# Splitting weight tiles on VectorE in halves throughout, in a four-layer transformer kernel

## The chip, the cores and the metric

One Trainium2 chip, eight cores, the same program on each: core c works on batch rows 2c and 2c+1 (128 tokens) and shares nothing with the others. The metric is the device time of the slowest core in microseconds (us), the median of several executions.

## The reference

Four layers, each an attention (or a mixing) with a gated residual and a feed-forward part with a gated residual, over `x` of 16 x 64 x 512 with a context of the same shape. In short:

```python
# layer 0: latents attend to context and latents; 32 heads of 128, 4 key/value heads; then an int8-like gated MLP
q, k, v = z @ Wq, concat(ctx, z) @ Wk, concat(ctx, z) @ Wv
x = x + tanh(g_xattn[0]) * (softmax(q k^T * scale) v) @ Wo
x = x + tanh(g_ffn[0]) * quantized_mlp(layernorm(x))
# layer 1: 32 heads, 8 key/value heads, rotary positions and a mask over the context; then a base matmul with 8 routed low-rank experts
# layer 2: 16 heads of 96, 4 key/value heads; then a base matmul with top-2 low-rank experts and a bias
# layer 3: autocorrelation of z and ctx by Fourier transforms, top-8 lags per channel, softmax, shifted sum; then a gated MLP of 1376
```

All in float32; z is the layer norm of x.

## The kernel before

**Splitting.** Each matmul with weights is made of three passes over reduced-precision operands (float32r): high x high, high x low, low x high. So each weight tile (128 partitions x 2048 columns of float32, some smaller) is loaded by a DMA into one of seven `raw` buffers, and then split into one of four `split` buffers: ScalarE copies it into the high part (step `HI`), VectorE subtracts that copy from the raw tile and writes the low part (step `LO`, function `split_lo`, L1203). There are 65 tiles. A split may be one operation over the whole tile or two over half of it each.

**Order.** Every engine's instructions follow one list of steps, written out by hand as text for each stage: `START`, `LAYER0`, `FEED0`, `LAYER1`, `FEED1`, `LAYER2`, `FEED2`, `MIX`, `FEED3`. Each engine does its own part of each step in the order of the list and waits on semaphores for what other engines make. In the text a step such as `SCORES:0:1` is layer 0, head group 1. A group of four heads goes through `QUERIES` (matmul with the group's weight tile), in layer 1 `QROPE` (rotary: VectorE multiplies, L1283 to L1285, GpSimd adds the halves, L1568), `QTURN` (transpose through bank t; then scaled into QT, by VectorE in layers 0 and 2, L1313), `SCORES` (matmul; then VectorE's row minimum into `bias`, L1322; then ScalarE's exponentials with their sums), `SCALE` (VectorE's reciprocal, L1331; then GpSimd's multiplication of the probabilities, L1584), `PTURN` (transpose through bank p), `PV` (matmul into bank v; ScalarE writes its high part, VectorE its low part, L1338), and `WO` (matmul with the output tile into bank o). `OUT` adds the layer's result to x (L1197). `WARM` steps are matmuls on the identity with no result. `KROPE` and `KTURN` are the same for keys. In the mixing stage, `MIX3` multiplies spectra on VectorE (L1511) and `RESULT3` transforms back and adds to x (L1517).

**Splits in the list.** The words `hi`, `lo`, `HI`, `LO` name no tile. `plan()` keeps one queue of halves for each of the two kinds and resolves a word when it comes to it:

```python
kind, i, h = queue[0]
own = [(kind, i, n) for n in range(h, 2 if whole else h + 1)]
free = i < SPLIT_SLOTS or last_use[tiles[i - SPLIT_SLOTS][0]] in used
if kind == "HI" and not free or kind == "LO" and any(("HI",) + w[1:] not in used for w in own):
    assert before is None
    return
steps.append((kind, i, 2) if len(own) == 2 else own[0])
```

`whole` is true for `HI` and `LO`. So `LO` takes both halves of the next tile in one operation if none of it is split yet, one half if the first is already done, and nothing if ScalarE's part isn't yet in the list. `lo` takes one half, or nothing. What a step needs and isn't split yet is split just ahead of it. The list has 71 `LO` and 64 `lo` words before; 31 `LO` words take a whole tile, 16 one half and 24 nothing.

**Waits around a split.** `split_lo` waits for ScalarE's `HI` of the same half. A tile's next load into its raw buffer waits for the last `LO` of the tile seven before. ScalarE's `HI` waits for the load and for TensorE's last use of the tile four before. Most weight matmuls wait for `HI` at their start and for `LO` before their last pass; `WO` and `DOWN3` wait for `LO` at their start.

Of the kernel before, what the change touches and what calls it, by code (L numbers as in the profile page):

```python
# [295 lines left out]
LAYER0 = """QUERIES:0:0 QUERIES:0:1 QTURN:0:0 HI hi LO KEYS:0:0 hi hi hi LO KEYS:0:1 QTURN:0:1 hi HI lo QUERIES:0:2 SCORES:0:0 lo
    QUERIES:0:3 LO hi LO SCORES:0:1 QTURN:0:2 SCALE:0:0 SCALE:0:1 LO QUERIES:0:4 PTURN:0:0 lo hi hi HI hi SCORES:0:2 QTURN:0:3 lo lo
    LO HI HI HI hi PV:0:0 QUERIES:0:5 PTURN:0:1 hi SCORES:0:3 SCALE:0:2 HI hi HI QTURN:0:4 MASK LO QUERIES:0:6 PV:0:1 PTURN:0:2 HI  # L300
    SCORES:0:4 SCALE:0:3 hi LO QTURN:0:5 lo HI WO:0:0 WO:0:1 PV:0:2 LO lo PTURN:0:3 hi HI SCALE:0:4 SCORES:0:5 WO:0:2 LO PV:0:3
    PTURN:0:4 lo lo LO HI HOT QTURN:0:6 lo QUERIES:0:7 PV:0:4 HI SCALE:0:5 lo SCORES:0:6 QTURN:0:7 LO SCALE:0:6 HI hi KEYS:1:0 GATES
    PTURN:0:5 SCORES:0:7 hi LO lo hi SCALE:0:7 WO:0:3 PV:0:5 hi lo HI hi ROPE KROPE:0 PTURN:0:6 LO WO:0:4 HI PV:0:6 PTURN:0:7 lo LO
    LO WO:0:5 LO LO lo hi lo PV:0:7 HI LO hi lo WO:0:6 hi hi hi lo hi HI HI lo HI HI LO HI HI WO:0:7 OUT:0"""
FEED0 = """LN:f0 VALUES:1:0 QUANT0 HI KTURN:0 lo lo hi lo HI LO VALUES:1:1 QTURN0:0 QTURN0:1 WARM:p:2:105 GATE0 KEYS:1:1 hi QUANT0I hi
    KROPE:1 QTURN0:2 lo HI DOWN0 WARM:p:15:104 LO"""
LAYER1 = """LN:a1 TURN:a1 LO QUERIES:1:0 HI HI KTURN:1 BLANK QROPE:0 LO hi QROPE:1 HI LO hi QUERIES:1:1 HI hi QTURN:1:0 QUERIES:1:2
    SCORES:1:0 hi QUERIES:1:3 QROPE:2 QTURN:1:1 hi LO HI HI SCALE:1:0 HI lo QUERIES:1:4 QTURN:1:2 HI hi QROPE:3 LO PTURN:1:0
    SCORES:1:1 SCORES:1:2 HI QUERIES:1:5 QROPE:4 LO HI HI hi SCALE:1:1 QTURN:1:3 QROPE:5 lo SCALE:1:2 HI PV:1:0 QUERIES:1:6 lo
    QTURN:1:4 PTURN:1:1 QROPE:6 lo hi HI hi SCORES:1:3 LO QTURN:1:5 PV:1:1 WO:1:0 hi HI PTURN:1:2 SCORES:1:4 SCALE:1:3 QUERIES:1:7  # L310
    QTURN:1:6 hi LO QROPE:7 lo HI LO hi PV:1:2 SCALE:1:4 PTURN:1:3 SCORES:1:5 hi SCALE:1:5 WO:1:1 lo PV:1:3 HI lo lo WO:1:2
    PTURN:1:4 lo HI SCORES:1:6 SCALE:1:6 lo hi PV:1:4 QTURN:1:7 hi PTURN:1:5 HI lo WO:1:3 SCORES:1:7 LO lo lo PV:1:5 PTURN:1:6 hi
    SCALE:1:7 HI WO:1:4 PV:1:6 PTURN:1:7 hi LO hi WO:1:5 lo PV:1:7 LO lo HI hi LO LO LO LO hi WO:1:6 LO WO:1:7 OUT:1 LO"""
FEED1 = """LN:f1 TURN:f1 WARM:v:7:106 LO LO LO MEAN1 HI hi LO LORA1 ROUTE1 SCORE1 COEF1 BASE1 HTURN1 BASE1LO lo UP1 HI lo WARM:v:13:107 hi
    hi ADD1 HI"""
LAYER2 = """LN:a2 TURN:a2 LO hi SPREAD:a2 hi QUERIES:2:0 HI VALUES:2:0 KEYS:2:0 KEYS:2:1 LO hi LO HI QTURN:2:0 hi VALUES:2:1 hi hi lo
    QUERIES:2:1 hi LO SCORES:2:0 LO QTURN:2:1 QUERIES:2:2 HI SCALE:2:0 SCORES:2:1 QTURN:2:2 PTURN:2:0 SCALE:2:1 QUERIES:2:3 LO
    PV:2:0 PTURN:2:1 hi SCORES:2:2 lo QTURN:2:3 lo lo SCALE:2:2 lo PV:2:1 LO hi HI lo WO:2:0 SCORES:2:3 SCALE:2:3 PTURN:2:2 WO:2:1
    hi LO PV:2:2 PTURN:2:3 lo HI hi LO HI PV:2:3 HI LO lo lo WO:2:2 HI WO:2:3 LO LO hi OUT:2"""
# [1434 lines left out]
```

## Time and profile before

| | |
|---|---|
| time, median of 3 runs | 322.14 us (320.45 to 332.55) |
| profiled execution | 322.0 us |
| its span, slowest core | 320.2 us (cores: 316.7 to 320.2 us) |
| TensorE busy | 295.4 us, 92% |
| VectorE busy | 246.1 us, 77%, of it splits 147.3 us in 99 operations |
| ScalarE busy | 205.3 us, 64% |
| GpSimd busy | 65.8 us, 21% |
| HBM read | 67.47 MB |

The profile is of one execution. Its page and timelines are of core 6, the slowest. Times are microseconds from the start of that core's span. PE is TensorE, PEld its weight loads, DVE VectorE, ACT ScalarE, POOL GpSimd, SP SyncE. Time that a step waits isn't counted as busy, but time that a started instruction is held up is.

### The profile page before, as it was taken

The numbers are of one execution on the slowest core, as the hardware profiler recorded it, in microseconds if no ns is written. First come the engines' busy times: TensorE is split into PE (matmuls) and PEld (weight loads), VectorE is DVE, ScalarE is ACT, GpSimd is POOL, SyncE is SP. The second block draws the span as 40 slices with busy tenths as digits, with TensorE's granted clock in tenths as the row PEclk, the third lists the DMA queues.
The fourth block names the chain that finished last, engine by engine and source line by source line (L and its number), as shares of the span: only waits on it lengthen the run. The fifth ranks groups of instructions, "written<-read, shape, count | busy, mean of one in ns | idle before, by whom it ended". The sixth has DMA issues, their size and how long they took to land.

```text
span 320.2 us, 4597 instructions; the slowest of 8 cores (316.7 to 320.2 us)
## 1 busy us (share of the span) xinstructions
PE 295.4 (92%) x1606; PEld 247.7 (77%) x1606; DVE 246.1 (77%) x380; ACT 205.3 (64%) x410; POOL 65.8 (21%) x47
## 2 busy tenths in 40 slices
...
GB/s 124 310 328 345 329 330 333 338 332 349 306 261 313 229 176 246 261 267 236 263 245 222 225 197 114 160 143 305 103 131 133 174 294 108 133 14 84 0 4 33
DMA packets 11112, 68.04 MB, mean 212 GB/s; under 512 B 1360, under 2 KB 1744, under 8 KB 4048
## 3 DMA queue, kind: packets, MB, share of 16 engines
...
HBM read 67.47 MB, written 0.26 MB: 212 GB/s over the span
## 4 chain that ended last, share of the span: by engine, by line
PE 68%; DVE 13%; issue 7%; ACT 5%; POOL 5%; DMA 1%; SPq 0%; DVEq 0%; ACTq 0%; POOLq 0%
PE bank_q L609 18%; PE bank_o L609 14%; DVE split L1203 5%; PE bank_s L744 5%; PE bank_q L591 5%; PE bank_s L609 4%; PE bank_v L765 4%; PE bank_q L628 3%; POOL prob L1584 2%; PE bank_t L723 2%; PE bank_p L753 2%; PE bank_p L628 2%; ACT prob L1073 2%; PE bank_t L640 1%; POOL qn L1568 1%
## 5 line engine op out<-in xcount | busy, mean ns | idle before, releaser
L1203 DVE TENSOR_TENSOR split<-raw,split 128x1024 fp32r<-128x1024 f32 (+5 forms) x99 | 147.3, 1510 | 9.5 <-ACT split L1004 9.2
L1004 ACT ACTIVATE split<-raw 128x1024 fp32r<-128x1024 f32 (+6 forms) x105 | 121.4, 1195 | 11.8 <-PE bank_o L609 6.7
L609 PE MATMUL bank_o<-split,OT 128*128 128x512 f32 (+1 forms) x240 | 62.4, 412 | 0.0
L609 PE MATMUL bank_q<-split,zT 128*128 128x512 f32 (+1 forms) x240 | 59.0, 394 | 0.0
L1584 POOL TENSOR_TENSOR prob<-prob,sinv 128x512 f32<-128x512 f32 (+1 forms) x20 | 30.8, 1538 | 114.3 <-DVE sinv L1331 114.3
L609 PEld LDWEIGHTS bank_o<-split,OT 128*128 128x128 f32 (+1 forms) x240 | 45.8, 194 | 10.5
L609 PEld LDWEIGHTS bank_q<-split,zT 128*128 128x128 f32 x240 | 43.6, 188 | 8.5 <-DVE split L1203 0.5
L1073 ACT ACTIVATE prob<-bank_s,bias 128x128 f32<-128x128 f32 (+1 forms) x80 | 26.8, 360 | 12.5 <-DVE bias L1322 12.5
L1568 POOL TENSOR_TENSOR qn<-rotary 128x512 f32<-128x512 f32 x9 | 23.5, 2606 | 29.6 <-DVE rotary L1285 29.6
L765 PE MATMUL bank_v<-PT,V 128*128 128x256 f32 (+1 forms) x80 | 22.7, 409 | 1.1 <-ACT PT L1004 0.7
L744 PE MATMUL bank_s<-KT,QT 128*128 128x128 f32 (+2 forms) x160 | 20.7, 272 | 0.0
L744 PEld LDWEIGHTS bank_s<-KT,QT 128*128 128x128 f32 (+1 forms) x160 | 19.9, 192 | 0.4
L1004 ACT ACTIVATE zT<-bank_t 128x256 fp32r<-128x256 f32 x12 | 4.0, 381 | 25.1 <-PE bank_t L640 25.1
L1611 POOL TENSOR_TENSOR ln<-ln,lnp 128x1 f32<-128x1 f32 x8 | 4.4, 551 | 73.7 <-DVE ln L1223 73.7
L1338 DVE TENSOR_TENSOR OT<-bank_v,OT 128x512 fp32r<-128x512 f32 (+1 forms) x20 | 13.7, 686 | 6.9 <-ACT OT L1004 6.4
L765 PEld LDWEIGHTS bank_v<-PT,V 128*128 128x128 f32 (+1 forms) x80 | 14.7, 194 | 4.6 <-issue 1.1
L591 PE MATMUL bank_q<-split,zT 128*128 128x512 f32 (+2 forms) x72 | 16.4, 374 | 1.5 <-ACT zT L1004 1.4
L1073 ACT ACTIVATION_READ_ACCUMULATOR prob<-bank_s,bias 128x1 f32 x80 | 17.5, 219 | 0.0
L1322 DVE TENSOR_REDUCE bias<-bank_s 128x4 f32<-128x512 f32 (+1 forms) x20 | 11.5, 575 | 6.9 <-PE bank_s L744 6.9
L591 PEld LDWEIGHTS bank_q<-split,zT 128*128 128x128 f32 x72 | 12.4, 188 | 4.8 <-ACT zT L1004 2.6
L753 PE MATMUL bank_p<-ident_sb,prob 128*128 128x128 f32 x80 | 12.2, 275 | 4.1 <-POOL prob L1584 4.1
L1004 ACT ACTIVATE OT<-bank_v 128x512 fp32r<-128x512 f32 (+1 forms) x20 | 12.2, 610 | 5.8 <-PE bank_v L765 5.8
...
## 6 DMA issues: line engine op xcount, KB each, us to landing
...
```

The lines of the kernel that those rows point to most:

```text
L591: mm = pe.matmul(out, rows[k][a], columns[k][b], start=a == b == k == 0, stop=a == 1 and k == n - 1)
L609: mm = pe.matmul(out, lhs[i][a], rhs[i][b], start=first and i == a == b == 0, stop=last and i == len(lhs) - 1 and (a, b) == passes[2][:2])
L628: pe.matmul(bank[name][:, 0:P], ident[:, :], ident[:, :], start=True, stop=True)
L744: mm = pe.matmul(bank[o][:, t * n:(t + 1) * n], QT[g % 2][0:hd, t * P:(t + 1) * P], KT[0:hd, k0:k0 + n], start=lay != 1, stop=lay != 1 or ...
L753: mm = pe.transpose(bank["p"][:, t * P:(t + 1) * P], prob[g % 2][:, t * P:(t + 1) * P], ident[:, :])
L765: mm = pe.matmul(bank["v"][0:hd, b * n:(b + 1) * n], V[:, v0:v0 + hd], PT[:, b * n:(b + 1) * n], start=True, stop=True)
L1004: act.activation(dst, src, ACT.Copy, **scaled).then_inc(act_done, one(step, event))
L1073: ins = act.activation(dst, bank["s%d" % (g % 2)][:, t * n:(t + 1) * n], ACT.Exp, bias=bias[:, c:c + 1], scale=-1.0, accum_out=ssum[:, c:c ...
L1203: dve.tensor_tensor(w[:, 1, half(i, h)], raw[i % RAW_SLOTS][:, half(i, h)], f(w[:, 0, half(i, h)]), ALU.subtract).then_inc(dve_done, one(s ...
L1338: dve.tensor_tensor(lo, bank["v"][0:hd, :].rearrange("p (b g q) -> p b g q", b=BC, g=G), f(hi), ALU.subtract).then_inc(dve_done, one(step, ...
L1568: pool.tensor_tensor(dst[:, :], turned[0][:, :], turned[1][:, :], ALU.add).then_inc(pool_done, one(step, "out"))
L1584: pool.tensor_tensor(pr, pr, inv, ALU.mult).then_inc(pool_done, one(step, "p"))
```

## The change

Every `LO` word of the list becomes two `lo` words. All other words stay, and no function changes. VectorE's splits are then 130 operations, each over half a tile, where they were 99, of which 31 over a whole one (26 of them of 2048 columns). As `plan()` resolves the words, two `lo` words take two halves also where a `LO` took one or nothing: 29 of the 130 halves then stand ahead of at least one step of VectorE that they stood behind before. These are 8a, 10a, 11a, 12a, 12b, 25a, 30a, 31a, 31b and all halves of tiles 32 to 38, and 49a, 53a, 57a, 58a, 59a, 63a (the number is the tile's, a and b its halves). ScalarE's order doesn't change. Cut to the lines with layers 0, 1 and the mixing:

```diff
-LAYER0 = """QUERIES:0:0 QUERIES:0:1 QTURN:0:0 HI hi LO KEYS:0:0 hi hi hi LO KEYS:0:1 QTURN:0:1 hi HI lo QUERIES:0:2 SCORES:0:0 lo
-    QUERIES:0:3 LO hi LO SCORES:0:1 QTURN:0:2 SCALE:0:0 SCALE:0:1 LO QUERIES:0:4 PTURN:0:0 lo hi hi HI hi SCORES:0:2 QTURN:0:3 lo lo
...
+LAYER0 = """QUERIES:0:0 QUERIES:0:1 QTURN:0:0 HI hi lo lo KEYS:0:0 hi hi hi lo lo KEYS:0:1 QTURN:0:1 hi HI lo QUERIES:0:2 SCORES:0:0 lo
+    QUERIES:0:3 lo lo hi lo lo SCORES:0:1 QTURN:0:2 SCALE:0:0 SCALE:0:1 lo lo QUERIES:0:4 PTURN:0:0 lo hi hi HI hi SCORES:0:2
...
-    SCORES:1:1 SCORES:1:2 HI QUERIES:1:5 QROPE:4 LO HI HI hi SCALE:1:1 QTURN:1:3 QROPE:5 lo SCALE:1:2 HI PV:1:0 QUERIES:1:6 lo
-    QTURN:1:4 PTURN:1:1 QROPE:6 lo hi HI hi SCORES:1:3 LO QTURN:1:5 PV:1:1 WO:1:0 hi HI PTURN:1:2 SCORES:1:4 SCALE:1:3 QUERIES:1:7
-    QTURN:1:6 hi LO QROPE:7 lo HI LO hi PV:1:2 SCALE:1:4 PTURN:1:3 SCORES:1:5 hi SCALE:1:5 WO:1:1 lo PV:1:3 HI lo lo WO:1:2
...
+    SCORES:1:1 SCORES:1:2 HI QUERIES:1:5 QROPE:4 lo lo HI HI hi SCALE:1:1 QTURN:1:3 QROPE:5 lo SCALE:1:2 HI PV:1:0 QUERIES:1:6 lo
+    QTURN:1:4 PTURN:1:1 QROPE:6 lo hi HI hi SCORES:1:3 lo lo QTURN:1:5 PV:1:1 WO:1:0 hi HI PTURN:1:2 SCORES:1:4 SCALE:1:3
+    QUERIES:1:7 QTURN:1:6 hi lo lo QROPE:7 lo HI lo lo hi PV:1:2 SCALE:1:4 PTURN:1:3 SCORES:1:5 hi SCALE:1:5 WO:1:1 lo PV:1:3 HI lo
+    lo WO:1:2 PTURN:1:4 lo HI SCORES:1:6 SCALE:1:6 lo hi PV:1:4 QTURN:1:7 hi PTURN:1:5 HI lo WO:1:3 SCORES:1:7 lo lo lo lo PV:1:5
...
-    PICK3:0 WARM:v:15:108 NORM3:0 WTURN3:0 lo LO REST3:1 PICK3:1 NORM3:1 hi MIX3:0 LO lo hi WTURN3:1 RESULT3:0 LO hi MIX3:1
-    RESULT3:1 SUM3"""
...
+    TOP3:1 PICK3:0 WARM:v:15:108 NORM3:0 WTURN3:0 lo lo lo REST3:1 PICK3:1 NORM3:1 hi MIX3:0 lo lo lo hi WTURN3:1 RESULT3:0 lo lo hi
+    MIX3:1 RESULT3:1 SUM3"""
```

## Rows read from the trace of the kernel before

**Rows 1.** The page: busy time of each engine; the chain that ended last, by engine.

```profile
PE 295.4 (92%) x1606; PEld 247.7 (77%) x1606; DVE 246.1 (77%) x380; ACT 205.3 (64%) x410; POOL 65.8 (21%) x47
...
PE 68%; DVE 13%; issue 7%; ACT 5%; POOL 5%; DMA 1%; SPq 0%; DVEq 0%; ACTq 0%; POOLq 0%
```

**Rows 2.** Groups by line, VectorE's splits by shape; who waited for them (us, times).

```profile
L1203 DVE TENSOR_TENSOR split<-raw,split 128x1024 fp32r<-128x1024 f32 x56 | 71.3, 1294 | 3.3 <-ACT split L1004 3.3
L1203 DVE TENSOR_TENSOR split<-raw,split 128x2048 fp32r<-128x2048 f32 x26 | 60.2, 2319 | 3.4 <-ACT split L1004 3.1
...
  PEld bank_q L609: 0.5, 1
```

**Rows 3.** Timeline of VectorE, START: start, us, instruction, count, idle before.

```profile
13.68 2.35 DVE L1203 TENSOR_TENSOR split<-raw,split 128x1024 fp32r<-128x1024 f32 x2
17.87 2.29 DVE L1203 TENSOR_TENSOR split<-raw,split 128x2048 fp32r<-128x2048 f32 x1 [1.84 <-ACT split L1004]
```

**Rows 4.** Timeline of VectorE and GpSimd where both work.

```profile
42.14 1.04 POOL L1584 TENSOR_TENSOR prob<-prob,sinv 128x512 f32<-128x512 f32 x1 [36.25 <-DVE sinv L1331]
...
160.93 3.46 DVE L1203 TENSOR_TENSOR split<-raw,split 128x1024 fp32r<-128x1024 f32 x2
...
161.15 2.15 POOL L1568 TENSOR_TENSOR qn<-rotary 128x512 f32<-128x512 f32 x1 [0.94 <-DVE rotary L1285]
...
246.15 2.26 DVE L1203 TENSOR_TENSOR split<-raw,split 128x2048 fp32r<-128x2048 f32 x1
246.31 3.00 POOL L1584 TENSOR_TENSOR prob<-prob,sinv 128x512 f32<-128x512 f32 x1 [5.44 <-DVE sinv L1331]
```

**Rows 5.** Timeline around SCORES 0:1 (bias), SCALE 0:0 (sinv) and PTURN 0:0 (bank_p).

```profile
40.18 1.07 ACT L1004 ACTIVATE split<-raw 128x1024 fp32r<-128x1024 f32 x1
...
40.69 0.68 DVE L1322 TENSOR_REDUCE bias<-bank_s 128x4 f32<-128x512 f32 x1
...
41.89 0.17 DVE L1331 RECIPROCAL sinv<-ssum 128x4 f32<-128x4 f32 x1
...
43.49 0.60 PE L753 MATMUL bank_p<-ident_sb,prob 128*128 128x128 f32 x4
```

**Rows 6.** Timeline, end of layer 0: ScalarE's split of tile 21, and OUT:0.

```profile
94.28 1.07 ACT L1004 ACTIVATE split<-raw 128x1024 fp32r<-128x1024 f32 x1 [1.17 <-PE bank_o L609]
...
97.65 0.75 DVE L1197 SCALAR_TENSOR_TENSOR x_sb<-bank_o,tanh_gates,x_sb 128x512 f32<-128x512 f32 x1
```

**Rows 7.** Timeline, layer 1: QROPE 4, QROPE 5, QTURN 1:5, PV 1:2's low half, PV 1:3.

```profile
141.95 0.69 DVE L1283 TENSOR_TENSOR rotary<-bank_q,cossin_q 128x512 f32<-128x512 f32 x1
...
146.69 0.69 DVE L1283 TENSOR_TENSOR rotary<-bank_q,cossin_q 128x512 f32<-128x512 f32 x1 [1.10 <-POOL qn L1568]
...
150.36 0.66 PE L723 MATMUL bank_t<-ident_sb,qn 128*128 128x128 f32 x4
...
164.31 0.68 DVE L1338 TENSOR_TENSOR OT<-bank_v,OT 128x512 fp32r<-128x512 f32 x1
...
165.13 1.10 PE L765 MATMUL bank_v<-PT,V 128*128 128x256 f32 x4 [0.38 <-DVE sinv L1331]
```

**Rows 8.** Timeline, layer 2: ScalarE's split of tile 49, bias 2:0, PTURN 2:1 and 2:3.

```profile
226.04 1.05 ACT L1004 ACTIVATE split<-raw 128x1024 fp32r<-128x1024 f32 x1
...
226.55 0.69 DVE L1322 TENSOR_REDUCE bias<-bank_s 128x4 f32<-128x512 f32 x1
...
235.57 0.66 PE L753 MATMUL bank_p<-ident_sb,prob 128*128 128x128 f32 x4 [1.69 <-POOL prob L1584]
...
249.36 0.66 PE L753 MATMUL bank_p<-ident_sb,prob 128*128 128x128 f32 x4 [1.49 <-POOL prob L1584]
```

**Rows 9.** Timeline, mixing stage: RESULT3:1's sum into x.

```profile
289.00 0.48 DVE L1517 SCALAR_TENSOR_TENSOR x_sb<-bank_t,tanh_gates,x_sb 128x256 f32<-128x256 f32 x1 [0.85 <-PE bank_t L951]
```

**Rows 10.** Span and mean granted TensorE clock of two cores.

```profile
core 4: 317.2 us, clock 0.994
...
core 6: 320.2 us, clock 0.977
```

More of the change, by code:

```diff
@@ L288, in tiles_of @@
     return []
-START = """LO LN:a0 WARM:q1:8:9 lo TURN:a0 SPREAD:a0 hi WARM:q1:14:102 TURN:ctx HI WARM:q1:13:103 lo SPREAD:ctx HI LO hi LO hi lo
-    VALUES:0:0 VALUES:0:1 LO hi lo hi lo"""
-LAYER0 = """QUERIES:0:0 QUERIES:0:1 QTURN:0:0 HI hi LO KEYS:0:0 hi hi hi LO KEYS:0:1 QTURN:0:1 hi HI lo QUERIES:0:2 SCORES:0:0 lo
-    QUERIES:0:3 LO hi LO SCORES:0:1 QTURN:0:2 SCALE:0:0 SCALE:0:1 LO QUERIES:0:4 PTURN:0:0 lo hi hi HI hi SCORES:0:2 QTURN:0:3 lo lo
[L300 to L308, printed above, removed]
-    SCORES:1:1 SCORES:1:2 HI QUERIES:1:5 QROPE:4 LO HI HI hi SCALE:1:1 QTURN:1:3 QROPE:5 lo SCALE:1:2 HI PV:1:0 QUERIES:1:6 lo
-    QTURN:1:4 PTURN:1:1 QROPE:6 lo hi HI hi SCORES:1:3 LO QTURN:1:5 PV:1:1 WO:1:0 hi HI PTURN:1:2 SCORES:1:4 SCALE:1:3 QUERIES:1:7
-    QTURN:1:6 hi LO QROPE:7 lo HI LO hi PV:1:2 SCALE:1:4 PTURN:1:3 SCORES:1:5 hi SCALE:1:5 WO:1:1 lo PV:1:3 HI lo lo WO:1:2
-    PTURN:1:4 lo HI SCORES:1:6 SCALE:1:6 lo hi PV:1:4 QTURN:1:7 hi PTURN:1:5 HI lo WO:1:3 SCORES:1:7 LO lo lo PV:1:5 PTURN:1:6 hi
-    SCALE:1:7 HI WO:1:4 PV:1:6 PTURN:1:7 hi LO hi WO:1:5 lo PV:1:7 LO lo HI hi LO LO LO LO hi WO:1:6 LO WO:1:7 OUT:1 LO"""
@@ L314 @@
[L314 to L319, printed above, removed]
@@ L320 @@
-FEED2 = """LN:f2 TURN:f2 CONTEXT3:0 BIAS2 ROUTE2 BASE2 HI lo BASE2LO HTURN2 ADD2"""
-MIX = """LN:a3 lo LO CONTEXT3:1 CONTEXT3:2 hi CONTEXT3:3 CONTEXT3:4 FORWARD3:0 FORWARD3:1 INVERSE3:0 INVERSE3:1 TOP3:0 REST3:0 LO TOP3:1
-    PICK3:0 WARM:v:15:108 NORM3:0 WTURN3:0 lo LO REST3:1 PICK3:1 NORM3:1 hi MIX3:0 LO lo hi WTURN3:1 RESULT3:0 LO hi MIX3:1
-    RESULT3:1 SUM3"""
-FEED3 = """LN:f3 hi WARM:v:7:110 TURN:f3 LO GATE3:0 HI LO HI LO GATE3:1 hi lo HTURN3:0 lo hi GATE3:2 lo hi GATE3:3 HTURN3:1 lo HTURN3:2 HI
-    hi lo LO hi GATE3:4 LO hi HI HTURN3:3 GATE3:5 DOWN3:0 lo HTURN3:4 DOWN3:1 LO HTURN3:5 WARM:v:1:109 DOWN3:2 ADD3 WARM:p:1:111"""
+START = """lo lo LN:a0 WARM:q1:8:9 lo TURN:a0 SPREAD:a0 hi WARM:q1:14:102 TURN:ctx HI WARM:q1:13:103 lo SPREAD:ctx HI lo lo hi lo lo hi lo
+    VALUES:0:0 VALUES:0:1 lo lo hi lo hi lo"""
```

23 lines of the change are left out of this document (added).

## The prediction

> **What bounds the kernel now.** I read the page first. TensorE's work makes 68% of the chain that ended last, VectorE's 13%, GpSimd's 5% [rows 1]. VectorE is busy 77% of the span [rows 1], so on average it has room; but the averages hide where it hasn't, and the timelines by engine show that. In layer 0 (40 to 97 us) and in layer 1 (121 to 191 us) TensorE runs step after step, and most waits it has are for a short step that VectorE or GpSimd does between two splits. So a split is free where it fills an idle stretch of VectorE, and costs its whole length where it stands ahead of a step that TensorE soon waits for. The change is to be read place by place: in time order over all engines, with the plan's list of steps beside it. The timelines of the other cores show the same waits in the same order, so such working can be carried a long way.
>
> **Part 1: 31 more instructions.** A half split costs 1.29 us in the mean, a whole one 2.32 [rows 2]; these means hold waits. Undisturbed, two halves back to back take 2.35 us and a whole one 2.29 [rows 3], since the second starts before the first is written. So a pair costs 0.07 us more, 31 of them 2.2 us of VectorE over the whole program. In stretches where VectorE sets the pace lie some eight of them (tiles 13, 15, 16, 18, 26, 27, 28, 60): at most 0.5 us on the path; from below, a half may start when only the first half of the ScalarE copy is done, but in no row of before does a whole split idle for that and TensorE then wait. I take 0.1 to 0.3 and count it within the terms below. Three extra semaphore steps and the like cost nothing that a row shows.
> The page "VectorE: DVE Perf Modes" of the Trainium skill (section on the TRN2 errata) gives a two-input fp32 operation (N+151)/0.96 ns, which fits the row of 2.28 to 2.29 us for 2048 columns. By its fixed part, paid in full for each of the 31, VectorE would have 4.9 us more to do (an estimate from that page) where the two rows make it 2.2.
>
> **Part 2: the order does not stay.** The word LO didn't always mean a whole tile: 31 times it took two halves, 16 times the one half that was left, 24 times nothing, as ScalarE's halves weren't yet planned. Each is now "lo lo", which takes two halves wherever they are to be had. I went through both plans: 29 half splits now stand at least one VectorE step earlier. The worst runs are tiles 30 to 38 in layer 1 (17 halves, up to three halves ahead), and single ones for tiles 8, 25, 49, 57, 58. TensorE waited for splits 0.5 us in all [rows 2], so having them sooner gains nothing directly. Prices, each against the start in the row:
> - Tile 8. Its first half now stands ahead of the bias of SCORES 0:1. ScalarE's copy runs 40.18 to 41.25, VectorE was there at 40.69: it waits 0.6, then splits 1.14, so bias, QT and the reciprocal slip by 1.76 (the reciprocal from 41.89 to 43.65). GpSimd's scaling takes 1.04, so PTURN 0:0 can start at 45.0 in place of 43.6 [rows 4, 5]. TensorE has no gap from here to the end of the layer and loses 1.4. The last splits of the layer hang on it: ScalarE's copy of tile 21 waits for TensorE at 94.28, then come VectorE's halves, then OUT:0 at 97.65 [rows 6]. Term: +1.3.
> - Tile 25 ahead of LN a1: the normalised rows come 1.14 later, but TensorE's warm-up matmuls run beside that and cover it; the low half of TURN comes 0.2 late. Term: +0.2, 1.1 if the cover is thinner.
> - Tiles 26 to 38, part 3.
> - Tile 49's first half now stands ahead of the bias of SCORES 2:0 and its copy lands at 227.1, where the bias was done at 226.55 [rows 8]: 1.7 late, 1.4 at TensorE. But TensorE then idled 1.69 for GpSimd at 235.57 [rows 8], and that swallows all but 0.2.
> - Tile 57 moves out of the way of GpSimd's NORM3:0 and ahead of TOP3:1: what the one gives the other takes: 0.
> - Tile 58's first half now runs between RESULT3:0 and the products of MIX3:1, which went without a gap and led to RESULT3:1 at 289.00 [rows 9]. Nothing covers it: +1.1. In the last stage VectorE has one half less before GATE3:1, and the same half back before GATE3:4: 0.
>
> **Part 3: VectorE and GpSimd shut each other out.** GpSimd's scaling that took 1.04 us alone took 3.00 when it began 0.16 after a whole split of 2.26 did: it ended 0.9 after the split [rows 4]. Behind a half its addition of 2.15 us ended 1.2 after the half, and the two halves around it took 3.46, not 2.35 [rows 4]. So GpSimd gets in after one instruction of VectorE, and VectorE's next waits for it. The page "SBUF — State Buffer" of the Trainium skill (section "SBUF: two separate sides") says the same as an exclusive lock held for the whole instruction, for a VectorE operation with two SBUF inputs against a GpSimd one that reads SBUF; the rows agree.
> With whole splits GpSimd waited 2.2 us but ran beside VectorE's next steps, which read PSUM. With halves it starts 1.1 sooner and VectorE's second half ends 1.1 later. That is good where TensorE waits for GpSimd, bad where it waits for what VectorE does next. In layer 1 I carried it through with a period of 1.14 per half, 3.38 for a pair with GpSimd in it, 1.27 for a rotation:
> - The pairs of tiles 27 and 28 end 1.25 and 1.5 late; PTURN 1:0 follows 0.5 late.
> - Tile 29's second half and tile 30's first now stand together ahead of the two biases: QROPE 4 starts at 144.1, not 141.95; GpSimd's sum of it ends at 147.8; QROPE 5 starts 148.86, not 146.69; its sum lands at 152.5. QTURN 1:5 needs that and had none to spare at 150.36: +2.2 [rows 7].
> - From QROPE 6 to the low half of PV 1:2 stood six halves and now stand eight (2.3 us): the low half of PV 1:2 goes from 164.31 to 169.1 [rows 7]. PV 1:3 on TensorE, at 165.13, waits for just that [rows 7]: +4.8, the 2.2 included. Behind it TensorE runs without a gap to OUT:1. VectorE has spare time again only after it.
> Term for layer 1: +4.7. Its lower end is nothing, if each forward move fell into idle time (rows don't say so), its upper end 6 if new stalls also cost clock.
> - In layer 2 the pair of tile 51 lets GpSimd in a half sooner, at a place where TensorE idled 1.49 for it [rows 8]; the next step then waits for PV 2:2's low half, so 0.6 of it is won.
>
> **Sum.** 1.3 + 0.2 + 4.7 + 0.2 - 0.6 + 0 + 1.1 = 6.9 us. The profiled execution took 322.0 us (span 320.2 on its slowest core), the median of three is 322.14, so the two scales agree: 329 us. The granted clock adds doubt: of before, core 6 has 320.2 us at a mean of 0.977 and core 4 317.2 at 0.994 [rows 10], the same program; core 6 loses its 3 us near 240 to 256, where TensorE idled. New idling in layer 1 may cost such 1 to 2 us, less idling near 235 and 249 may give as much back. I count none.
>
> **Rivals.**
> - The cost is the moved order alone: GpSimd doesn't get in between two halves as often as I let it, as the queues drift apart. Then layer 1 loses the two extra halves and 0.3, 2.6 us, and the tile 51 gain is gone: 1.3 + 0.2 + 2.6 + 0.2 + 1.1 = 5.4, 327.5 us. For it: only one row shows a pair with GpSimd inside.
> - Nothing to measure: the forward moves fall mostly into idle time, and 31 times 0.07 is hidden. 322.5 us. For it speak VectorE's 23% of idle time; against it the rows at 150.36 and 165.13 with no slack.
> - Faster: halving GpSimd's waits is worth more than the order costs. It decides at 235.57 and 249.36, where TensorE idled 1.69 and 1.49 for GpSimd behind a whole split: 1.1 each, and with the idling gone the slowest core keeps the clock and its 3.0 us: 322 - 2.2 - 3.0 = 316.8. It needs the forward moves in layers 0 and 1 to cost next to nothing; the sign turns where they cost 5.2 us.
>
> **Chances and range.** A difference of 2% (6.4 us) is about what a measurement of this kernel tells from none. My forecast 0.50 (327.5 to 332), order alone 0.27 (325 to 328.6), nothing 0.15, faster 0.08. The range takes in the first two and most of the third: 322.3 to 331.8. Slower than 328.6: most of the forecast's case, 0.36; faster than 315.7: 0.03, a part of the last; the rest, 0.61, is within.
>
> **What would show it.** VectorE's splits: 130 instructions, none of 2048 columns, together some 10 us longer in their means where GpSimd stands in one. A wait of 0.6 for ScalarE ahead of a half near 41, TensorE's idle of 1.4 near 44. In layer 1 an idle of TensorE ahead of QTURN 1:5 (bank_t) and one of about 3 us ahead of PV 1:3 (bank_v) for VectorE. GpSimd's operations of 3.0 to 3.2 us shrink to about 2.1. The idle of 1.69 near 235 shrinks. OUT:0 about 99, OUT:1 about 197. I am wrong if PV 1:3's wait is under 1 us, or if the halves around GpSimd take 2.35.

## The result, and the profile after

The changed kernel took 328.9 us in the median (327.6 to 339.51, 4 runs), the kernel before beside it 321.84 (320.45 to 332.55, 4 runs): ratio 1.0221 with an interval of 1.0158 to 1.0284, so slower, by 2.2% (1.6 to 2.8%). The forecast was 329.0. In some executions of any of these kernels, before included, some cores run at a granted clock near 0.9 and the whole takes 330 us or more; comparisons leave these executions out, and for kernels that met few others the text reads cores with a mean granted clock of 0.96 or more.

The profiled execution took 329.41 us. Its spans, two of the eight cores (core, span, mean granted clock):

```profile
core 2: 327.6 us, clock 0.984
...
core 7: 323.3 us, clock 0.995
```

The page, which is of core 2, the slowest: busy times and chain, and the splits' line (L1203 of before is L1206 now); then who waited for the splits:

```profile
PE 295.3 (90%) x1606; PEld 246.6 (75%) x1606; DVE 253.8 (77%) x411; ACT 205.0 (63%) x410; POOL 55.5 (17%) x47
...
PE 62%; DVE 19%; issue 8%; ACT 6%; POOL 3%; DMA 1%; SPq 0%; ACTq 0%; DVEq 0%; POOLq 0%
...
L1206 DVE TENSOR_TENSOR split<-raw,split 128x1024 fp32r<-128x1024 f32 (+3 forms) x130 | 155.0, 1228 | 10.2 <-ACT split L1007 9.7
```

```profile
  PEld bank_q L612: 1.8, 2
  PE bank_q L612: 1.2, 1
```

Against [rows 1], TensorE has the same work; VectorE has 7.7 us more busy time and 19% of the chain in place of 13%, GpSimd 10.3 us less and 3% in place of 5%. The splits make all of VectorE's 7.7 (155.0 for 147.3); I had expected some 10. Now where, in order of time, all on core 6 as the rows of before (start, us, instruction, idle before).

Tile 8, and the pair of halves at tile 18 with GpSimd's key rotation inside, then OUT:0:

```profile
40.63 1.06 ACT L1007 ACTIVATE split<-raw 128x1024 fp32r<-128x1024 f32 x1 [0.16 <-DMA raw<-in_weights]
...
41.72 1.23 DVE L1206 TENSOR_TENSOR split<-raw,split 128x1024 fp32r<-128x1024 f32 x1 [0.56 <-ACT split L1007]
...
44.06 0.17 DVE L1334 RECIPROCAL sinv<-ssum 128x4 f32<-128x4 f32 x1
...
45.41 0.65 PE L756 MATMUL bank_p<-ident_sb,prob 128*128 128x128 f32 x4 [1.44 <-POOL prob L1587]
...
88.91 3.46 DVE L1206 TENSOR_TENSOR split<-raw,split 128x1024 fp32r<-128x1024 f32 x2
...
89.14 2.14 POOL L1571 TENSOR_TENSOR qn<-rotary 128x512 f32<-128x512 f32 x1 [2.95 <-DVE rotary L1288]
...
93.11 1.10 PE L768 MATMUL bank_v<-PT,V 128*128 128x256 f32 x4 [0.60 <-DVE OT L1341]
...
100.49 0.74 DVE L1200 SCALAR_TENSOR_TENSOR x_sb<-bank_o,tanh_gates,x_sb 128x512 f32<-128x512 f32 x1
```

VectorE waits 0.56 for ScalarE, and TensorE 1.44 for GpSimd, as worked out; [rows 5] had none. The 0.60 at 93.11 (PV 0:7) was in no step of mine.

LN a1, and layer 1:

```profile
122.02 0.66 PE L643 MATMUL bank_t<-ident_sb,zn 128*128 128x128 f32 x4 [1.19 <-DVE zn L1222]
...
137.31 3.44 DVE L1206 TENSOR_TENSOR split<-raw,split 128x1024 fp32r<-128x1024 f32 x2
...
140.81 1.20 PE L612 MATMUL bank_q<-split,zT 128*128 128x512 f32 x4 [1.22 <-DVE split L1206]
...
147.16 0.68 DVE L1286 TENSOR_TENSOR rotary<-bank_q,cossin_q 128x512 f32<-128x512 f32 x1
...
151.89 0.65 DVE L1286 TENSOR_TENSOR rotary<-bank_q,cossin_q 128x512 f32<-128x512 f32 x1
...
155.52 0.66 PE L726 MATMUL bank_t<-ident_sb,qn 128*128 128x128 f32 x4 [1.19 <-POOL qn L1571]
...
167.18 4.58 DVE L1206 TENSOR_TENSOR split<-raw,split 128x1024 fp32r<-128x1024 f32 x3
...
171.68 0.68 DVE L1341 TENSOR_TENSOR OT<-bank_v,OT 128x512 fp32r<-128x512 f32 x1
...
172.50 1.10 PE L768 MATMUL bank_v<-PT,V 128*128 128x256 f32 x4 [2.85 <-DVE sinv L1334]
...
173.25 4.68 PE L612 MATMUL bank_o<-split,OT 128*128 128x512 f32 x12
```

TensorE waits 1.19 at QTURN 1:5 and 2.85 at PV 1:3, where [rows 7] have 0 and 0.38. (Both rows of PV 1:3 name `sinv`, VectorE's short step right behind the low half; what PV 1:3 needs is bank v, which that low half frees.) The three halves at 167.18, with one rotary sum of GpSimd inside, end right ahead of the low half at 171.68. Then the twelve matmuls at 173.25 take 4.68 us where they took 3.15 before (at 165.88), and still take 3.15 on core 1: TensorE had idled 2.85 and part of them ran at the lower of its two levels, 1.2 and not 2.4 GHz (a granted clock of 1.00 is 2.4). The stretches of cores 6 and 1 show it (window, its length, busy us of PE, PEld, DVE, ACT, POOL, granted clock, DMA share, GB/s):

```profile
150.00:172.00 22.00, 18.27 (x104) 15.05 (x103) 22.00 (x28) 14.48 (x33) 10.85 (x7) 1.00 0.85 291
172.00:180.00 8.00, 7.50 (x33) 6.39 (x34) 5.43 (x9) 5.17 (x12) 2.12 (x2) 0.79 0.69 237
```

```profile
150.00:165.00 15.00, 13.61 (x69) 11.18 (x68) 15.00 (x21) 10.66 (x28) 8.16 (x6) 0.89 0.89 267
...
173.00:181.00 8.00, 8.00 (x47) 6.90 (x46) 5.57 (x8) 7.50 (x20) 2.23 (x2) 1.00 0.70 226
```

On core 1 (and 5) the clock fell earlier, behind QTURN 1:5, where VectorE (busy 15.00 of 15.00) set the pace: it cost nothing there. PV 1:3 waited 1.30 and not 2.85, and the stage from LN a1 to LN f1 took 77.5 us instead of 79.0 on the six other cores.

Layer 2 and the mixing stage:

```profile
240.67 0.66 PE L756 MATMUL bank_p<-ident_sb,prob 128*128 128x128 f32 x4 [0.31 <-POOL prob L1587]
...
253.39 1.93 POOL L1587 TENSOR_TENSOR prob<-prob,sinv 128x512 f32<-128x512 f32 x1 [3.81 <-DVE sinv L1334]
...
255.37 0.66 PE L756 MATMUL bank_p<-ident_sb,prob 128*128 128x128 f32 x4 [0.43 <-POOL prob L1587]
...
257.15 1.07 PE L768 MATMUL bank_v<-PT,V 128*96 128x256 f32 x4 [1.12 <-DVE OT L1341]
...
294.66 0.48 DVE L1520 SCALAR_TENSOR_TENSOR x_sb<-bank_t,tanh_gates,x_sb 128x256 f32<-128x256 f32 x1 [1.06 <-PE bank_t L954]
```

GpSimd's 3.00 [rows 4] became 1.93, TensorE's waits of 1.69 and 1.49 [rows 8] became 0.31 and 0.43.

A measure that the experiments share is the length of each stage, from one layer norm's statistics on VectorE to the next (BATCH_NORM_STATS2; median of the cores named, us; a: attention or mixing, f: feed-forward, the number is the layer; ADD3 is the last sum into x):

| kernel | a0 to f0 | to a1 | to f1 | to a2 | to f2 | to a3 | to f3 | to ADD3 |
|---|---|---|---|---|---|---|---|---|
| before, 8 cores | 94.8 | 19.5 | 74.1 | 15.2 | 50.5 | 9.9 | 20.1 | 27.5 |
| after, 8 cores | 97.1 | 20.6 | 79.0 | 15.2 | 49.0 | 9.9 | 20.8 | 27.5 |
| in_place, 8 cores | 95.4 | 19.7 | 75.1 | 15.2 | 48.0 | 9.9 | 18.4 | 27.6 |
| moved_whole, 8 cores | 96.0 | 20.6 | 77.0 | 15.2 | 51.3 | 9.9 | 20.9 | 27.5 |
| layer1_only, 8 cores | 95.4 | 19.5 | 78.3 | 15.2 | 48.0 | 9.9 | 19.2 | 27.6 |
| single_moves, cores 4 to 7 | - | 20.6 | 74.3 | 15.2 | 49.0 | 9.9 | 21.1 | 27.6 |
| late_moves, cores 4 and 7 | - | 19.7 | 78.2 | 15.2 | 48.0 | 10.2 | 18.4 | 27.6 |
| early_moves, 8 cores | 95.4 | 19.5 | 75.8 | 15.2 | 48.0 | 9.9 | 18.4 | 27.6 |
| pairs_49_51, 8 cores | 94.7 | 19.5 | 74.1 | 15.2 | 48.0 | 9.9 | 18.4 | 27.5 |

(A dash: the granted clock was under 1 in layer 0 on those cores, which hides differences of 2 us.) After against before: +2.3, +1.1, +4.9, 0, -1.5, 0, +0.8, 0, together 7.6, by the median of each stage, where the medians of the times differ by 7.1.

### The profile page after: what moved, and what is told of

It is laid out like the page before. It is cut to its first block, busy times and chain, and to the rows that moved or that the text cites. A ratio compares the mean times of both kernels' runs of the same rounds, so it can differ in the third digit from the quotient of the medians.

```text
span 327.6 us, 4628 instructions; the slowest of 8 cores (323.3 to 327.6 us)
## 1 busy us (share of the span) xinstructions
PE 295.3 (90%) x1606; PEld 246.6 (75%) x1606; DVE 253.8 (77%) x411; ACT 205.0 (63%) x410; POOL 55.5 (17%) x47
## 4 chain that ended last, share of the span: by engine, by line
PE 62%; DVE 19%; issue 8%; ACT 6%; POOL 3%; DMA 1%; SPq 0%; ACTq 0%; DVEq 0%; POOLq 0%
PE bank_q L612 16%; PE bank_o L612 15%; DVE split L1206 8%; PE bank_s L612 4%; PE bank_s L747 4%; PE bank_q L594 4%; PE bank_v L768 4%; PE bank_q L631 3%; PE bank_p L756 2%; PE bank_t L726 2%; ACT prob L1076 2%; ACT split L1007 2%; POOL prob L1587 1%; DVE x_sb L1200 1%; DMA ident_sb<-in_ident 1%
## 5 line engine op out<-in xcount | busy, mean ns | idle before, releaser
L1206 DVE TENSOR_TENSOR split<-raw,split 128x1024 fp32r<-128x1024 f32 (+3 forms) x130 | 155.0, 1228 | 10.2 <-ACT split L1007 9.7
L612 PEld LDWEIGHTS bank_o<-split,OT 128*128 128x128 f32 (+1 forms) x240 | 45.6, 193 | 10.3
L1587 POOL TENSOR_TENSOR prob<-prob,sinv 128x512 f32<-128x512 f32 (+1 forms) x20 | 25.5, 1275 | 124.1 <-DVE sinv L1334 124.1
L1076 ACT ACTIVATE prob<-bank_s,bias 128x128 f32<-128x128 f32 (+1 forms) x80 | 26.8, 359 | 19.8 <-DVE bias L1325 19.7
L768 PE MATMUL bank_v<-PT,V 128*128 128x256 f32 (+1 forms) x80 | 20.8, 383 | 4.6 <-DVE sinv L1334 2.9
L1571 POOL TENSOR_TENSOR qn<-rotary 128x512 f32<-128x512 f32 x9 | 19.2, 2133 | 33.1 <-DVE rotary L1288 30.3
L747 PE MATMUL bank_s<-KT,QT 128*128 128x128 f32 (+2 forms) x160 | 21.6, 280 | 0.5 <-DVE QT L1316 0.5
L747 PEld LDWEIGHTS bank_s<-KT,QT 128*128 128x128 f32 (+1 forms) x160 | 20.7, 199 | 1.2 <-DVE QT L1316 0.9
```

What stands on the lines that cost most here:

```text
L612: mm = pe.matmul(out, lhs[i][a], rhs[i][b], start=first and i == a == b == 0, stop=last and i == len(lhs) - 1 and (a, b) == passes[2][:2])
L747: mm = pe.matmul(bank[o][:, t * n:(t + 1) * n], QT[g % 2][0:hd, t * P:(t + 1) * P], KT[0:hd, k0:k0 + n], start=lay != 1, stop=lay != 1 or ...
L768: mm = pe.matmul(bank["v"][0:hd, b * n:(b + 1) * n], V[:, v0:v0 + hd], PT[:, b * n:(b + 1) * n], start=True, stop=True)
L1076: ins = act.activation(dst, bank["s%d" % (g % 2)][:, t * n:(t + 1) * n], ACT.Exp, bias=bias[:, c:c + 1], scale=-1.0, accum_out=ssum[:, c:c ...
L1206: dve.tensor_tensor(w[:, 1, half(i, h)], raw[i % RAW_SLOTS][:, half(i, h)], f(w[:, 0, half(i, h)]), ALU.subtract).then_inc(dve_done, one(s ...
L1571: pool.tensor_tensor(dst[:, :], turned[0][:, :], turned[1][:, :], ALU.add).then_inc(pool_done, one(step, "out"))
```

## The experiments

### Halves without moving anything, and moving without halves

in_place makes the halves in exactly the places of the wholes:

```diff
-            steps.append((kind, i, 2) if len(own) == 2 else own[0])
+            steps.extend([(kind, i, 2)] if len(own) == 2 and not (kind == "LO") else own)
```

> The list before, each whole split of VectorE made as two halves at exactly its old place (130 operations, none moved). Theory A (the moved order is the cost): within 1.5 us of the kernel before. Pairs with GpSimd's operation between their halves cost +0.6 at tile 18 (layer 0), +0.5 at tiles 27 and 28, +0.6 at tile 33; the pairs of tiles 49 and 51 give back 1.0 and 0.6 in layer 2, since GpSimd's scaling takes 1.9 in place of 3.0; sum about 0, 320 to 323.5 us. Theory B (the extra instructions and their shutting out of GpSimd are the cost, wherever they stand): 326 us or more. Theory C (the halves help and only the order spoils it): under 319 us.

moved_whole is the changed kernel with the halves merged where they follow each other in VectorE's order:

```diff
+    mine = [p for p, s in enumerate(steps) if s[0] == "LO" or "dve" in signals(s)]
+    for p, q in reversed(list(zip(mine, mine[1:]))):
+        a, b = steps[p], steps[q]
+        if a[0] == b[0] == "LO" and a[1] == b[1] and a[1] in WHOLE:
+            steps[q] = ("LO", a[1], 2)
+            del steps[p]
```

> The list after, but where both halves of one of the 31 tiles follow each other on VectorE they are one operation again (21 whole splits, the moved halves stay moved). Theory A: still slower than before, 326 to 328 us: 1.4 at PTURN 0:0, 1.1 ahead of TURN a1, 3 to 4 in layer 1 where six halves became eight ahead of PV 1:2, 1.1 at RESULT3:1; GpSimd's operations behind whole splits stay at 3.0 to 3.2. Theory B: within 1.5 us of before.

moved_whole: 327.71 us (327.36 to 328.24), ratio 1.0196, interval 1.0154 to 1.0238. So 5.8 of the 7.1 us are lost with 21 of the 31 tiles whole again (the other ten stay in halves, as the new order parts them): the order is the main cost.

in_place: one time to compare, 319.57 us, beside 320.03 to 322.21 of before; spans of its eight cores 315.1 to 317.8, where [rows 10] have 317.2 and 320.2. That is a little below what theory A allowed and above theory C. Three more timings of it were made, for an interval; the last had this expectation:

> The same edit as in_place once more, in five rounds, as no timing of it so far was quiet enough for an interval. Stages of two profiled executions: layer 0 +0.8, up to LN a1 0 to +0.2, layer 1 +1.0, layer 2 1.7 to 2.5 less, mixing 0 to 1.7 less. So 319 to 320.5 us, ratio 0.992 to 0.996. Rival (halves cost VectorE what the rows of one execution hide): ratio 1.000 or more.

None of the three gave a time to compare, so there is no interval. The cores at a granted clock of 0.96 or more took 316.2 us in the median in the last timing, those of before 317.6. By the medians of the stages in_place has +0.6, +0.3, +1.0, 0, -2.5, 0, -1.7. At equal clock nothing of that is left: +0.8 in layer 0 (below), 0, +1.0 in layer 1, -1.7 in layer 2 (49.7 to 48.0), and 20.0 for 20.0 in the mixing stage on the cores where its clock fell; the rest is granted clock. In practice this order isn't faster: the median of the last timing is 332.6 us beside 322.22, as in all 6 of its executions some cores ran at a granted clock near 0.9, in 5 of 11 of before (in all four timings 21 of 22, and 20 of 32). Chance alone would seldom give that, yet early_moves, with the same halves and three of them moved, has it in 2 of 5. Why stays open.

The stages also say what is missing when wholes come back. In moved_whole tile 51's whole split holds GpSimd again for 3.00, and PTURN 2:3 waits 1.49 for it. Layer 2 takes 49.7 on core 1, whose clock held there, 0.7 more than after's 49.0, and 51.3 on the seven others, whose granted clock was 0.90 behind that wait (core 4, 246.4 to 263.6). The wait of PV 1:3 is nearly as long as after's (core 4):

```profile
170.38 1.10 PE L775 MATMUL bank_v<-PT,V 128*128 128x256 f32 x4 [2.78 <-DVE sinv L1341]
...
249.72 3.00 POOL L1594 TENSOR_TENSOR prob<-prob,sinv 128x512 f32<-128x512 f32 x1 [3.81 <-DVE sinv L1341]
```

### Layer 1 alone

in_place, with the text of LAYER1 taken from the change.

> in_place, and in addition layer 1's part of the list as after (halves of tiles 30 to 38 moved forward). Theory A: in_place plus 4.5 us: TensorE idles about 1 ahead of QTURN 1:5 and nearly 3 ahead of PV 1:3. If the moves of the other stages make the loss: no more than 1.5 above in_place.

One time to compare, 323.15 us, 3.6 more than in_place's one; spans 318.4 to 321.3. The stage takes 78.3, 3.2 more than in_place, where 4.5 was expected. The forward moves of this layer cost 3.2 us and another 1.5 where the clock fell behind them (79.8 on two cores). QTURN 1:5 and PV 1:3 on core 3, whose clock was 1.00 throughout:

```profile
152.90 0.66 PE L724 MATMUL bank_t<-ident_sb,qn 128*128 128x128 f32 x4 [1.19 <-POOL qn L1569]
...
169.88 1.10 PE L766 MATMUL bank_v<-PT,V 128*128 128x256 f32 x4 [2.85 <-DVE sinv L1332]
```

### Which moves in layer 1

Both are in_place with single halves moved:

```diff
+    for i, h, ahead in MOVED:
+        steps.remove(("LO", i, h))
+        steps.insert(steps.index(ahead), ("LO", i, h))
+# late_moves: 32a ahead of QROPE 6, 32b SCORES 1:3, 33a and b PV 1:1, 34a and b QROPE 7, 35a, 35b and 36a PV 1:2
+# early_moves: 30a ahead of SCORES 1:1, 31a SCALE 1:1, 31b SCALE 1:2
```

> All splits in halves in their old places, but nine halves of layer 1 (32a to 36a) put where the change puts them, so that eight halves stand between QROPE 6 and PV 1:2 as in the change and not six; the three of tiles 30 and 31 ahead of the biases and SCALE 1:1 stay behind. in_place needs 75.1 us from LN a1 to LN f1, the whole order of the change 78.3. Theory (two more halves of 1.14 stand ahead of PV 1:2's low half, TensorE waits for them at PV 1:3): 77.3, PV 1:3 waits 3.4, QTURN 1:5 0. Rival (the late sum of QROPE 5 is the whole cost, the queue behind it had room): 75.1 to 75.5. Other rival (the queue is the whole cost): 78.3.

> All splits in halves in their old places, but the three halves of tiles 30 and 31 put where the change puts them (30a ahead of the biases of layer 1, 31a ahead of SCALE 1:1, 31b ahead of SCALE 1:2). Stage from LN a1 to LN f1: in_place 75.1 us, late_moves 78.2, the whole order of the change 78.3. Theory (VectorE's queue is a sum up to PV 1:2's low half; halves moved within it change what comes early, not when the sum ends): QTURN 1:5 waits 1.2 for GpSimd, but PV 1:3's wait is shorter by as much, and the stage takes 75.1 to 75.6. Rival (the prediction's: rotary 5 and all that follows comes 2.2 late, half of it from these halves): 76.2 to 77.3.

late_moves: 78.2 on the two cores whose clock held in this stage; no time to compare (336.52 to 338.48). early_moves: 320.35 us in the median of the three times to compare (319.89 to 320.82), stage 75.8, between what its theory and its rival allowed. TensorE in early_moves (core 4), QTURN 1:5 and PV 1:3; then late_moves (core 7) and in_place (core 4), PV 1:3:

```profile
154.47 0.66 PE L727 MATMUL bank_t<-ident_sb,qn 128*128 128x128 f32 x4 [1.19 <-POOL qn L1572]
...
168.78 1.10 PE L769 MATMUL bank_v<-PT,V 128*128 128x256 f32 x4 [0.18 <-DVE sinv L1335]
```

```profile
172.46 1.10 PE L770 MATMUL bank_v<-PT,V 128*128 128x256 f32 x4 [3.07 <-DVE sinv L1336]
```

```profile
166.88 1.10 PE L765 MATMUL bank_v<-PT,V 128*128 128x256 f32 x4 [1.11 <-DVE sinv L1331]
```

My theory for late_moves said 77.3: wrong count. From PV 1:0 to PV 1:2 it has ten halves against in_place's seven, so 3 times 1.14 is 3.4, and 3.1 was measured; the second rival, the queue as the whole cost, had 78.3. With the early three alone TensorE loses 1.19 at QTURN 1:5 but PV 1:3's wait shrinks from 1.11 to 0.18: net +0.7. VectorE's queue up to PV 1:2's low half is a sum, and what counts is how many halves are in it. Counted from LN a1 in the resolved lists, with starts in us from LN a1's statistics (the stage by the same core):

| kernel, core | halves up to PV 1:2's low half | QROPE 4 | QTURN 1:5 | low half of PV 1:2 | PV 1:3 | stage |
|---|---|---|---|---|---|---|
| before, 4 | 20 | 24.0 | 32.4 | 46.3 | 47.2 | 74.1 |
| in_place, 4 | 20 | 24.5 | 32.8 | 47.3 | 48.1 | 75.1 |
| early_moves, 4 | 20 | 26.1 | 34.5 | 48.0 | 48.8 | 75.8 |
| single_moves, 7 | 19 | 23.6 | 32.0 | 46.4 | 47.3 | 74.3 |
| late_moves, 7 | 23 | 24.5 | 32.9 | 50.6 | 51.4 | 78.2 |
| layer1_only, 3 | 23 | 26.1 | 34.5 | 50.6 | 51.5 | 78.3 |
| after, 1 | 22 | 25.3 | 33.7 | 49.9 | 50.7 | 77.5 |
| after, 4 | 22 | 25.3 | 33.7 | 49.8 | 50.6 | 79.0 |

The three halves more make 3.1 and 3.2 us. single_moves and after have one half less than the others, as 25a now stands ahead of LN a1. Up to PV 1:3 the two cores of after agree within 0.1; behind it the granted clock makes 1.5.

### Four single halves, each in its own stage

```diff
+MOVED = [(8, 0, ("SCORES", 0, 1)), (25, 0, ("LN", ("a", 1))), (49, 0, ("SCORES", 2, 0)), (58, 0, ("MIX3", 1))]
```

> All splits in halves in their old places, but four single halves put where the change puts them: 8a ahead of the bias of SCORES 0:1, 25a ahead of LN a1, 49a ahead of SCORES 2:0's bias, 58a ahead of MIX3:1. Each lies in another stage, so the stages tell them apart. By the prediction's own terms, over in_place: layer 0 +1.3, up to LN a1 +0.2 (1.1 without cover), layer 2 +0.2, mixing +1.1. By what the profile after shows: +1.4, +1.1, +1.0, +0.8, together 4.3, so 323.5 us where in_place has 319.3. Rival: what the change lost in layer 0 comes from the halves of tile 18 around GpSimd and from 10a to 12b, then layer 0 stays within 0.3 of in_place.

No time to compare (333.15 to 334.48); the stages: 25a +0.9 up to LN a1 and -0.8 in layer 1, where it no longer stands at the start; 49a +1.0; 58a +1.1 (19.4 against 18.4 on one core, 21.1 against 20.1 on three). For tile 8 I take the stretch from the bias of SCORES 0:0 to OUT:0 on cores whose clock was 1.00 in it: before 60.91, in_place 61.76, single_moves 63.14 (core 7), moved_whole 62.28 and after 63.13 (core 4). So 8a costs 1.4, whether with halves or wholes, the pair of tile 18 the 0.8 that in_place adds, and the rival's second part (10a to 12b) nothing.

### The lock, and a version that is faster

pairs_49_51: before, with halves in place for tiles 49 and 51 alone. quarters_49_51: those two as four operations of 512 columns. apart_51: pairs_49_51 with 51b behind PV 2:2.

```diff
+# pairs_49_51, in split():
+            steps.extend([(kind, i, 2)] if len(own) == 2 and not (kind == "LO" and i in (49, 51)) else own)
+# quarters_49_51, in split_lo, for the two whole splits:
+                for c in range(4):
+                    part = slice(own.start + c * size, own.start + (c + 1) * size)
+                    ins = dve.tensor_tensor(w[:, 1, part], raw[i % RAW_SLOTS][:, part], f(w[:, 0, part]), ALU.subtract)
+# apart_51: as pairs_49_51, and
+MOVED = [(51, 1, ("LO", 52, 0))]
```

> The kernel before with only the splits of tiles 49 and 51 made as two halves in place. Lock theory (GpSimd gets in after one instruction of VectorE): its scalings of groups 2:1 and 2:3 take 1.9 in place of 3.0, TensorE's idle ahead of PTURN 2:1 falls from 1.7 to about 0.6 and ahead of PTURN 2:3 from 1.5 to about 0.4; layer 2 is 1.6 us shorter, up to 3 more on cores whose clock fell there; 318 to 320.5 us. If GpSimd waits for a while of its own, not for the instruction: 3.0 stays and the time of before.

> The kernel before, with only the whole splits of tiles 49 and 51 issued as four operations of 512 columns. pairs_49_51 has 317.2 us, its two GpSimd scalings of 512 columns take 1.93 where a whole split made them 3.00. Theory (GpSimd gets in between any two instructions of VectorE): they take about 1.4, TensorE's waits of 0.63 and 0.43 for them shrink to about 0.1 and 0, and the time is 316.2 to 316.8. Rival (GpSimd only gets in when about a microsecond has gone, whatever the instructions are; or the waits are handed on to VectorE's step behind, which ends later by two fixed parts): 1.93 and 317.2 to 317.6.

> pairs_49_51 (317.2 us), with the second half of tile 51 behind the low half of PV 2:2 and not ahead of it. In pairs_49_51 TensorE waits 1.12 us at PV 2:3 for that low half, which VectorE held behind the second half of the split. Theory: that wait goes, nothing else in the layer was waiting for tile 51's second half, layer 2 takes 47.0 and not 48.0 us, the time is 316.0 to 316.4. Rival: TensorE's WO 2:2, which wants its weight tile's low part whole, or ScalarE's copy behind it, takes over what PV 2:3 gives back: 48.0 and 317.2, or a little more.

pairs_49_51: 317.19 us (three times 316.95 to 317.31), ratio 0.9867, interval 0.9817 to 0.9918, so faster than the kernel before by 1.3% and below the 318 to 320.5 expected. quarters_49_51 has no time to compare (330.8 to 333.86), apart_51 one, 317.31. VectorE's split, GpSimd's scaling 2:3, and TensorE's waits for it and for the low half at PV 2:3, in pairs_49_51 and then in quarters_49_51 (core 4 of both, granted clock 1.00 there):

```profile
243.39 3.17 DVE L1203 TENSOR_TENSOR split<-raw,split 128x1024 fp32r<-128x1024 f32 x2
...
243.56 1.93 POOL L1584 TENSOR_TENSOR prob<-prob,sinv 128x512 f32<-128x512 f32 x1 [3.80 <-DVE sinv L1331]
...
245.54 0.66 PE L753 MATMUL bank_p<-ident_sb,prob 128*128 128x128 f32 x4 [0.43 <-POOL prob L1584]
...
247.31 1.07 PE L765 MATMUL bank_v<-PT,V 128*96 128x256 f32 x4 [1.12 <-DVE OT L1338]
```

```profile
247.55 3.31 DVE L1207 TENSOR_TENSOR split<-raw,split 128x512 fp32r<-128x512 f32 x4
...
247.71 1.40 POOL L1588 TENSOR_TENSOR prob<-prob,sinv 128x512 f32<-128x512 f32 x1 [3.93 <-DVE sinv L1335]
...
251.61 1.07 PE L765 MATMUL bank_v<-PT,V 128*96 128x256 f32 x4 [1.79 <-DVE OT L1342]
```

GpSimd's 1.04 of work takes 3.00 behind a whole split, 1.93 behind a half, 1.40 behind a quarter: it waits out the one instruction that VectorE has begun, here 2.0, 0.9 and 0.4 us of it. The Trainium skill's page "SBUF — State Buffer" (section "SBUF: two separate sides") gives this as an exclusive lock for the whole instruction; the three lengths agree with it. VectorE pays what GpSimd gets: its splits take 2.26 [rows 4], 3.17 and 3.31, and with quarters TensorE's wait moved from the probabilities to PV 2:3's low half, 1.79. Layer 2 took 48.3 on that core, not less than 48.0, so quarters bring nothing beyond halves. So of that theory the scalings came out, the waits' end did not, and the rival's second part (the waits are handed on) did. In apart_51 the wait at PV 2:3 fell by 0.43 only, from 1.12 to 0.69: TensorE now waits for ScalarE's copy of the probabilities (PT), as it also did in the kernel before. The layer took 47.9, 0.15 less and not 1.0 (core 7):

```profile
246.89 1.10 PE L769 MATMUL bank_v<-PT,V 128*96 128x256 f32 x4 [0.69 <-ACT PT L1008]
...
249.79 0.68 DVE L1342 TENSOR_TENSOR OT<-bank_v,OT 96x512 fp32r<-96x512 f32 x1
250.39 3.58 DVE L1207 TENSOR_TENSOR split<-raw,split 128x544 fp32r<-128x544 f32 x4
253.90 0.74 DVE L1201 SCALAR_TENSOR_TENSOR x_sb<-bank_o,tanh_gates,x_sb 128x512 f32<-128x512 f32 x1
```

And OUT:2 now starts right behind VectorE's own last splits, where in pairs_49_51 it waited 0.21 for TensorE. Neither bound had a name in my theory or its rival.

pairs_49_51 gained 4.7 us by medians, more than its two pairs explain: layer 2 is 1.7 shorter on cores whose clock held (49.7 to 48.0) and 5.0 on cores 0 and 6, and on six of eight cores the mixing stage 1.7. Mixing stage of core 4, before and then pairs_49_51, by window:

```profile
267.00:287.00 20.00, 17.63 (x95) 13.82 (x94) 14.58 (x55) 12.41 (x37) 2.10 (x2) 0.91 0.28 93
```

```profile
265.00:283.50 18.50, 16.13 (x97) 12.82 (x96) 14.65 (x56) 12.44 (x37) 2.10 (x2) 1.00 0.30 98
```

Same work, granted clock 0.91 and 1.00. On all eight cores of before the stage takes 20.0 to 20.1, on most of in_place, early_moves and pairs_49_51 18.4. That the shorter waits of layer 2 are what keeps the clock 20 us later is argued, not shown.

## Why the prediction was right, and where it wasn't

The time, 329.0 for 328.9, is closer than its parts. By stages the forecast had 1.3, 0.2, 4.7, -0.4 and 1.1 (layer 0, up to LN a1, layer 1, layer 2, mixing), measured are 2.3, 1.1, 4.9, -1.5 and 0.8. Up to OUT:1 the change lost 2.1 us more than forecast (OUT:1 came at 199.66, not about 197), and behind it 1.4 less. That these meet is luck.

- **Tile 8, +1.3.** Measured 1.4, by the wait worked out. Right; only the start of PTURN 0:0, which I gave as 43.6, is 43.49 in [rows 5].
- **Part 1, a pair costs 0.07, pairs on the path at most 0.5.** Wrong in one place: I priced tile 18's pair as undisturbed. GpSimd's key rotation gets in between, the pair takes 3.46, PV 0:7 waits 0.60, and layer 0 loses 0.8 (in_place). The rule of part 3 stood in my text, and I didn't apply it to layer 0.
- **Tile 25, +0.2.** Its cover was thinner than I took it: the warm-up matmuls were over and TensorE idled 1.19. The stage lost 1.1, my upper bound; 0.8 of it came back in layer 1 (single_moves). Net 0.1 to 0.3.
- **Layer 1, +4.7.** Measured +3.4 where the clock cost nothing, +4.9 on six of eight cores. The mechanism was the one named (PV 1:3 waits for PV 1:2's low half behind VectorE's queue), and in layer1_only its steps come nearly as worked out: against before QROPE 4 is 2.1 late (forecast 2.15), QTURN 1:5 2.1 (2.2), the low half 4.3 (4.8). Two terms were missing. Tile 25's first half left this same queue when it moved ahead of LN a1, which gives 0.8 back; I had left it in. And the granted clock took 1.5 on six cores, of which I counted none. With the 0.5 too much at the low half these nearly cancel. I also missed QUERIES 1:4's wait of 1.22 for tile 28; it takes the place of a wait of 0.90 that PTURN 1:0 had before.
- **Tile 49, +0.2.** Near enough. The move costs 1.0 over in_place, and TensorE's wait at PTURN 2:1 covers it, as I had it: in moved_whole, where this tile is in halves by its move and tile 51 is whole, layer 2 takes 49.7 on core 1, as it does before on cores whose clock held. What I didn't see is that halving the tile in place wins 1.06 at this wait, and the move spends just that.
- **Tile 51, -0.6.** Right at full clock: 49.0 for moved_whole's 49.7. Without the move of 49, halves at both tiles shorten layer 2 by 1.7, each wait of TensorE for GpSimd by 1.06, less 0.43 more at PV 2:3 (pairs_49_51). The medians have -1.5 for both terms, as they hold the clock that four cores of before lost (51.3 and 53.0 us).
- **Tiles 57 and 58, +1.1.** Measured +1.1 in single_moves for 58a alone, +0.8 in the change. Of the stage's splits only 57a moves there as well; that it gives the 0.3 back (forecast 0) is by difference, not tested alone.
- **Rival "order alone", 327.5.** The order alone, in moved_whole, measured 327.71: the size was right and the rival's reason wrong. GpSimd does get in between two halves (in the change its busy time fell by 10.3 us, and the pairs around its sums take 3.43 to 3.46), but in place that costs 0.8 and 1.0 in layers 0 and 1 and wins 1.7 in layer 2.
- **Rival "faster", 316.8.** Its mechanism is real where nothing moves: pairs_49_51 has 317.19, with clock given back as that case had it. In the change the moves up to OUT:1 cost 6.4 with the clock (1.4, 1.1, -0.8, 3.2 and 1.5), more than the 5.2 at which the sign turns.
